# Expert weights of the second layer loaded in 2 KB runs, with the first product's columns read at a stride of four

**Profiler page.** The page is one execution under the profiler, slowest core; times in us unless marked ns, Lnnn a source line. Parts: engine busy times, 40 slices in busy tenths (PEclk is TensorE's granted clock), DMA queues, the critical chain, the costliest instruction groups (busy, mean ns, idle before and its releaser), DMA issues.

```text
span 2436.2 us, 45270 instructions
## 1 busy us (share of the span) xinstructions
PE 1820.3 (75%) x10824; PEld 904.8 (37%) x10824; DVE 1915.7 (79%) x3854; ACT 1574.0 (65%) x3161; POOL 713.7 (29%) x1290
## 2 busy tenths in 40 slices
PE   5877778764588888888888888888888837777776
PEld 4766667653122222222222222222222223333333
DVE  5355554444799999999999999999999637776766
ACT  1232323232599999999999999999999702222222
POOL 1222333221122222222222222222222135454442
PEclk7888888887699999999999999999999858887778
DMA  2465666664211111111111111111111000000000
GB/s 70 139 164 161 162 162 158 159 175 101 49 31 30 30 30 30 30 30 30 30 30 30 30 30 30 30 30 30 30 30 30 12 0 0 13 7 7 7 7 13
DMA packets 175793, 131.92 MB, mean 54 GB/s; under 512 B 44176, under 2 KB 162392, under 8 KB 175736
## 3 DMA queue, kind: packets, MB, share of 16 engines
q1 hardware_dynamic: 172152, 125.19, 20.4%
q0 software_dynamic: 3584, 6.12, 0.8%
HBM read 98.38 MB, written 32.78 MB: 54 GB/s over the span
## 4 chain that ended last, share of the span: by engine, by line
ACT 28%; issue 27%; PE 20%; DVE 9%; POOL 8%; ACTq 1%; SPq 1%; DMA 1%; POOLq 0%; DVEq 0%
ACT x_t L1099 8%; PE ps L848 6%; PE ps L828 6%; ACT xr_t L1099 5%; ACT x L1090 3%; ACT rest L1090 3%; PE ps L966 3%; POOL pw_out L1356 3%; ACT xf_t L1099 3%; ACT h_cur L1104 2%; POOL arena L1264 2%; POOL xs_dram L1252 1%; PE ps L815 1%; ACT xin L1090 1%; POOL rstd L1236 1%
## 5 line engine op out<-in xcount | busy, mean ns | idle before, releaser
L1590 DVE TENSOR_REDUCE stat<-ps 128x1 f32<-128x746 f32 x768 | 709.2, 924 | 5.7 <-PE ps L815 5.7
L828 PE MATMUL ps<-parts 99*128 99x373 bf16 (+1 forms) x1536 | 391.4, 337 | 141.1 <-ACT x_t L1099 61.9
L815 PE MATMUL ps<-parts 96*128 96x373 bf16 (+1 forms) x1536 | 390.0, 336 | 135.7 <-ACT x L1090 59.4
L848 PE MATMUL ps<-x_t,v_head 128*17 128x373 f32 (+1 forms) x1536 | 316.1, 490 | 0.0
L1099 ACT ACTIVATE x_t<-ps 128x746 f32<-128x746 f32 x384 | 307.3, 800 | 7.6 <-PE ps L828 7.6
L815 PEld LDWEIGHTS ps<-parts 96*128 96x128 bf16 (+1 forms) x1536 | 107.2, 110 | 469.2 <-ACT xin L1090 120.3
L1319 POOL CAST mp<-stat 128x6 bf16<-128x6 f32 x128 | 24.2, 189 | 864.5 <-DVE stat L1590 864.5
L828 PEld LDWEIGHTS ps<-parts 99*128 99x128 bf16 (+1 forms) x1536 | 107.5, 109 | 388.5 <-ACT x_t L1099 168.0
L1090 ACT ACTIVATE xin<-ps,stat 128x746 f32<-128x746 f32 x192 | 170.4, 887 | 23.9 <-DVE stat L1590 22.9
L1596 DVE TENSOR_REDUCE stat<-x_t 128x1 f32<-128x746 f32 x192 | 176.5, 919 | 0.0
L1596 DVE TENSOR_REDUCE stat<-xin 128x1 f32<-128x746 f32 x192 | 176.4, 919 | 0.0
(11 more groups left out here) (256 smaller groups left out, 3286.9 us busy)
## 6 DMA issues: line engine op xcount, KB each, us to landing
arena<-in_L_ffn_w SPq DMA_DIRECT2D x176, 256.0 KB, 3.2
parts<-parts_dram SPq DMA_DIRECT2D x896, 24.0 KB, 1.7
parts_dram<-parts SPq DMA_DIRECT2D x256, 72.0 KB, 2.1
parts<-parts_dram SPq DMA_DIRECT2D x128, 72.0 KB, 1.9
max_dram<-mp_t SPq DMA_DIRECT2D x512, 1.1 KB
parts<-parts_dram SPq DMA_DIRECT2D x128, 48.0 KB, 1.7
arena<-xs_dram SPq DMA_DIRECT2D x8, 704.0 KB, 4.9
ys_dram<-arena SPq DMA_DIRECT2D x16, 256.0 KB, 2.9
```

What stands on the lines that cost most here:

```text
L815: last = nc.tensor.matmul(ps[0:m, 2 * (t % 2) + r, 0:W], q_st[slot][0:SK, c0:c0 + m], k_st[slot][0:SK, r * PITCH:r * PITCH + W], start=Tru ...
L828: last = nc.tensor.matmul(ps[0:m, 4 + r, 0:W], k_st[slot][0:STACK, c0:c0 + m], q_st[slot][0:STACK, r * PITCH:r * PITCH + W], start=True, s ...
L848: last = nc.tensor.matmul(ps[c:c + VD, bank, 0:W], v_head[slot // 2][0:m, k, :], e_ring[n_slot(slot, k)][0:m, r, 0:W], start=(kt == 0), st ...
L1590: nc.vector.tensor_reduce(stat[slot][:, 0, t:t + 1], ps[:, 2 * (t % 2):2 * (t % 2) + 2, 0:W], XY_AXES, ALU.max, negate=True).then_inc(s["n ...
```

**Timings so far.**

| | us |
|---|---|
| median of 3 runs | 2442.55 |
| profiled execution, its own time | 2437.96 |
| profiled execution, span | 2436.2 |
| TensorE busy in the span | 1820.3 (75%) |
| VectorE busy | 1915.7 (79%) |
| ScalarE busy | 1574.0 (65%) |
| GpSimd busy | 713.7 (29%) |

**Reference program.**

```python
idx1 = jnp.argmax(probs, axis=-1)                       # one expert of 6 for each position
...
xn = _layernorm(expert_in, gamma)
hidden = jax.nn.gelu(jnp.einsum('ebcd,edh->ebch', xn, w1), approximate=False)
expert_out = jnp.einsum('ebch,ehd->ebcd', hidden, w2)
out = jnp.einsum('ebcd,bnec->bnd', expert_out, combine)
```

**Change tried.** Hidden unit `4h + k` now lies in partition `h`, block `k` of the `w2` tile, where it was unit `128k + h`. A partition of the tile so holds four neighbouring rows of `w2`, one run of 2,048 bytes in memory, where it had four runs of 512 bytes. To match, block `k` of the first product takes the columns `k, k+4, k+8, ...` of the `w1` tile: 128 float32 values of each partition at a distance of 16 bytes, where they were neighbours. The `w1` load, the number of instructions and the bytes moved are unchanged.

```diff
@@ load_expert (SyncE)
-                sp.dma_start(w2_ring[slot], L0_ffn_w2[bass.ds(e, 1), :, :].rearrange("a (k h) d -> h (a k) d", k=HC)).then_inc(w_ready[slot], 16)
+                sp.dma_start(w2_ring[slot], L0_ffn_w2[bass.ds(e, 1), :, :].rearrange("a (h k) d -> h (a k) d", k=HC)).then_inc(w_ready[slot], 16)
@@ ffn, "up" (TensorE)
                     for k in range(HC):
-                        last = nc.tensor.matmul(ps[:, 2 + j % 2, k * P:(k + 1) * P], w1_ring[slot][:, k * P:(k + 1) * P],
+                        last = nc.tensor.matmul(ps[:, 2 + j % 2, k * P:(k + 1) * P], w1_ring[slot][:, k:HID:HC],
                                                 xs_t[:, j * P:(j + 1) * P], start=True, stop=True)
```

**Estimate beforehand.** TensorE, working in fixed order, was taken as stopped at each turn's head by transfers and normalisations. Sparing it 0.7 us a turn, 5 to 6 us over eight turns, with the strided read free, gave 2437 us, range 2420 to 2482.

**Effect.** Change in run time: +0.78%.

| | before | after |
|---|---|---|
| median, us | 2440.86 (6 runs) | 2460.85 (6 runs) |
| ratio, 95% interval | | 1.0078, 1.0053 to 1.0102 |
| profiled execution, its own time | 2437.96 | 2462.10 |
| profiled execution, span | 2436.2 | 2460.3 |

The change made the kernel slower by 0.8%, about 19 us. The time of before is that of all six runs beside the changed kernel, so it differs a little from the three runs shown earlier.

What follows compares the result with a forecast made beforehand.

Steps and rivals of the forecast that it cites:

- The step that failed: First products' read of w1 at a stride of four: taken as no slower, since no row shows a strided one.
- The way to the other side: First products: doubled load adds 0.9 us to each of 88, some 60% on TensorE's path, 48 us, 2490 us; slower side 0.27.
- the loads have nearly no slack: any slower read shows at once: First products: eight weight loads take 0.97 us beside 1.06 us of matmuls, so a slower read lengthens them directly.
- The gain: Turn heads: lighter w2 loads let h_two start earlier behind the gathers, sparing TensorE 0.7 us a turn, 5 to 6 us.
- The step before it: DMA queue: about a third of a packet's 46 ns is fixed, so 33,792 fewer packets free some 32 us per engine.
- That expert weights are hardly waited for: First part: expert weights cost waits of 6.0 us in five places of the whole span; earlier w2 brings nothing directly.
- The slower side: Whole kernel: slower by over 0.3%, chance 0.27, against 0.37 within 0.3% and 0.36 faster.
- the central forecast: Whole kernel: 2437 us, with 5 to 6 us gained over eight turns and none in the later parts.

**Why the prediction was wrong.**

**The step that failed: the strided weight read was taken as no slower.** The forecast was 2437 us, a gain of 5 to 6 us from a lighter w2 load, with the read of `w1` at a stride of four costed at nothing, because no row showed a strided one. The main cause of the measured outcome is that read: with one float32 taken out of every 16 bytes, a weight load takes 244 ns in place of 121 at the higher of the clock's two levels, 2.4 GHz, and a first product, eight such loads with their matmuls, 2.03 us in place of 1.06. With the stride alone, and w2 loaded as before, the kernel took 2463.63 us, 1.0098 times the kernel before (1.0066 to 1.0130); with the new w2 load alone it took 2431.39 us, 0.9960 times (0.9942 to 0.9978). The whole change, 1.0078, agrees with the two together, 1.0058, within its interval of 1.0053 to 1.0102.

**The way to the other side was named rightly, and its size was not.** The prediction also priced a read that doubles the load: 0.9 us on each of 88 first products, 60% of it on TensorE's path, 48 us in all and a time of 2490 us, though its own range ended at 2482. The doubling came, with 0.97 us. Its effect on the time was about half of what was priced: 23.3 us with the stride alone, 29.5 us between the kernel with the new w2 load alone and the whole change. In the six turns of the first part that are alike, 66 first products at 0.97 us would be 64 us. With the stride alone the busy time of the first products rose by 43.3 us there, and the turns grew by 21.7 us. Three things took the rest:

- At the lower of the clock's two levels, 1.2 GHz, the strided read costs little. Two first products at the head of a turn took 3.77 us before the change, at a granted clock of 0.50, and 4.02 us after it, at 0.52: 0.13 us for each, where it is 0.97 us at 2.4 GHz. By the trace, 19 of the 66 first products in those turns ran at the low level before the change. The step "the loads have nearly no slack: any slower read shows at once" holds nearly in full at the high level alone.
- TensorE had idle time, 93.6 us in those turns, and with the stride alone 12.0 us of the longer work went into it. The wait for VectorE's `parts` alone fell from 25.2 to 13.1 us.
- TensorE was granted a higher clock, 0.90 in the mean in place of 0.86, and its other work, the same instructions, took 210.5 us in place of 220.0. Why the grant rose was not tested; what the records show is that it rose when the engine was idle less.

With both halves together the turns grew by less, 15.3 us, as the new w2 load gives some of it back. The first turn that has first products, in which the last stage of the pipeline has nothing to do yet, grew most: 6.9 us against 2.55 in the mean of the six after it.

**The gain was sized about right at the wait and too small in the whole.** The forecast was that the new w2 load lets `h_two`, the sum behind the gathers, start earlier, and that this spares TensorE 0.7 us a turn. It started 0.78 us earlier behind the turn's first transposes with both halves (6.74 to 5.96 us) and 0.66 us with the new w2 load alone, and TensorE's wait for the normalisation behind it fell by 0.6 us a turn (14.4 to 10.7 us in six). But this half alone brought about 9 us, not 5 to 6, since TensorE's work also took less time at a slightly higher mean clock (0.88 against 0.86); its idle time as a whole fell by only 2.1 us in the six turns. The forecast had no term for the clock, so that its gain came near the measured one is in part chance. The step before it, that a third of a packet's 46 ns is fixed and 32 us are freed on each DMA engine, was too high: 17 us were freed, 8 ns for each packet saved. The 46 ns are a mean over packets of many sizes; by the trace one of 512 bytes, the size that went away, took 28 ns before. That expert weights are hardly waited for, so that an earlier w2 brings nothing directly, held.

**The chances.** The slower side had 27%, and the range reached to 2482 us, so it held the time; the central forecast had the sign wrong, because two unlike cases, a free strided read and a doubled one, were answered with the first. The loss that the doubled read brings, 23 us, outweighs the 9 us that the w2 load brings, so the sign hung on the read alone.

The new w2 load with neighbouring columns pairs the hidden units wrongly and so is no kernel to use. The answer that keeps the sum right and part of the gain: with columns two apart (8 bytes) and runs of 1 KB, the kernel took 2435.34 us, 0.9976 times the kernel before (0.9957 to 0.9995), with first products at 1.11 us.

**What to carry to other kernels.**

A layout that gives the DMA longer runs is paid for by whoever reads the tile with a stride: price that reader first, and for TensorE's float32 stationary operand keep at least two elements in each 16 bytes. Read the price at both levels of the clock, since a read that adds 0.97 us at 2.4 GHz added 0.13 us at 1.2 GHz. And don't multiply a longer instruction by its count: look how much idle time, and how much time at the low clock, its engine has around it.

**What the runs showed of the hardware.**

- A float32 weight load of 128 columns, taken as an eighth of eight in a row, is 121 ns with neighbouring columns (0.97 us for eight), 128 ns with a stride of two (1.02 us), and 244 ns with a stride of four (1.95 us), all at a granted clock of 1.00. The Trainium skill, TensorE: Matmul & The Clock Gate, section "LDWEIGHTS (loading the stationary operand)", gives the number of columns over 1.2 as the nanoseconds of a load, by which 128 would take 107 ns, an estimate; the neighbouring case is near it and the stride of four is over twice it.
- At the low level the strided read costs little, 4.02 us against 3.77 for two first products at granted clocks of 0.52 and 0.50. A strided first product at the high level, 2.03 us, is about as slow as one with neighbouring columns at the low level, 1.92 us. That one, and a stretch of each kind, in the kernel before at the low level and in the changed kernel at the high level (us of the stretch, busy us of PE, PEld, DVE, ACT, POOL, granted clock, DMA share, GB/s):

```profile
98.38 1.92 PE L750 MATMUL ps<-arena 128*128 128x128 f32 x8
...
98.40:100.20 1.80, 1.80 (x10) 1.80 (x10) 0.68 (x7) 0.81 (x1) 0.97 (x1) 0.50 0.06 17
```

```profile
427.20:429.00 1.80, 1.80 (x10) 1.80 (x9) 0.00 (x0) 0.28 (x1) 0.00 (x0) 1.00 0.00 0
```

  The same number of matmul records lies in 1.80 us of both, at granted clocks of 0.50 and 1.00.
- With 2,048 bytes to a packet in place of four packets of 512, the DMA engines were busy for 8 ns less for each packet saved, about a sixth of the mean packet's 46 ns.
